# Row maxima that reach the second scores by a product with a selector instead of through DRAM

## The chip, the cores and the metric

The kernel runs on one core of a Trainium2 chip. The metric is the device time of one execution in microseconds. Five engines work side by side, each with an instruction queue of its own: TensorE (PE, with its weight loads shown apart as PEld), VectorE (DVE), ScalarE (ACT), GpSimd (POOL) and SyncE (SP, which here only issues transfers). They wait for each other through semaphores.

## The reference, cut to what matters

A transformer block over 16 batches of 256 tokens of width 256: a modulated layer norm, attention with 16 heads of 16 columns, a gated residual, a second modulated norm, and a mixture of 32 experts with 6 chosen per token and a shared one. What the change touches is the softmax of the attention:

```
q = q * cos(rot);  k = k * sin(rot)
scores = einsum('bshd,bthd->bhst', q, k) / sqrt(dh) * spiral_weight
attn = softmax(scores, axis=-1)
out = einsum('bhst,bthd->bshd', attn, v)
```

The softmax is taken with the row maximum subtracted before the exponential.

## The kernel before

The program has two parts one behind the other: `attention` (with the routing of tokens to experts) and `ffn`. Only `attention` is changed.

`attention` is a software pipeline over batches. In each step up to seven batches are in flight, called n0 to n6: n0 is normalised, n1 gets its projections q, k and v, n2 its first scores and maxima and the first part of its second scores, n3 the rest of its second scores and the products with v, n4 the output projection, the residual and the second norm, n5 the routing, n6 the scatter of rows to the experts. A step has 16 slots, one for each head (`i` on PE and ACT, `h` on DVE). The order of instructions on each engine is written out by hand by slot. The first steps and the last ones are unrolled; ten in between run in a loop.

q and k are split into a high and a low part. SP stores them to DRAM and loads them back stacked along the partitions, so that one product over the rows of the stack gives a score at nearly full precision: `q_st` and `k_st` hold, for each head, the parts at rows 0 to 31 and 48 to 79. The k part is loaded with its source broadcast over two. Rows 32 and 33 of `q_st` are for the negated row maxima (high and low part), and the same rows of `k_st` hold ones; the rest of the gap is zero.

Scores are computed twice. `scores1(n, h)` gives them with the query along the partitions (zeros at rows 32 and 33 of `q_st`); DVE reduces them to maxima (`mx`, L678). For each group of four heads, PE transposes the maxima (`transpose_max`, L915), ACT negates them into `nmx[:, g, 0]` (L532), DVE subtracts to get the low part (L685), ACT stores both to DRAM (`store_max`, L539) and loads them back as rows 32 and 33 of `q_st` (`load_max`, L546). `scores2(n, h)`, LAG = 9 slots after the first scores, gives the scores with the key along the partitions and the maximum already subtracted by the product itself (L892), ready for ACT's exponential (L519). It waits for `max_rows` at the first head of each group:

```
if h % HG == 0:
    pe.wait_ge(max_rows[h // HG], n.done(16))
```

Before each load of a stack, SP writes zeros to rows 32 and 33 of `q_st` (L285). SP's order in a step is: load x for n0 (L261) and for n4 (L264), the modulation rows (L268), stores of q and k (L278), then for each half of the heads the zero rows (L285), two loads of q (L292) and two of k (L298), with a wait for the landed stores in between; x1 (L303) and h2 (L306) are stored in between and at the end.

At slot 13 PE transposes z of n0 (L871) into the same PSUM bank that the third group's maxima use, so it waits for DVE's subtraction of that group. At slot 6 DVE adds the x loaded for n4 (L798).

Of the kernel before, what the change touches and what calls it, by code (L numbers as in the profile page):

```python
# [7 lines left out]
F32 = mybir.dt.float32  # L8
# [8 lines left out]
H, DH = 16, 16  # L17
# [22 lines left out]

PART_ROWS = (0, 48)
MAX_ROW = 32
GAP = PART_ROWS[1] - MAX_ROW - 2
STACK = 80
MAX_BANK = (0, 0, 1, 2)
# [62 lines left out]
def attention(nc, x, cT, wmod, wqT, wkT, wvT, woT, bq, bk, bv, bo, spiral, helix, gate_w, h2_dram, x1_dram, modr_dram,  # L108
              xs_dram, qk_dram, max_dram, ident, padt, wk_all, base, run):

    ctx = ExitStack()
    with ctx:
        def sb(name, shape, dt=F32):
            return ctx.enter_context(nc.sbuf_tensor(name, shape, dt))

        def sem(name):
            return ctx.enter_context(nc.semaphore(name))
# [18 lines left out]
        gw = sb("gw", [P, KD, E])  # L136
        ones_blk = sb("ones_blk", [2, S])
        zero_blk = sb("zero_blk", [GAP, S], F32R)

# [16 lines left out]
        mx = sb("mx", [P, TT, H])  # L156
        nmx = sb("nmx", [HG, NG, 2, S], F32R)
        pt = sb("pt", [P, 8, TT, S])
# [42 lines left out]
        names = """c_loaded mod_loaded w_loaded b_loaded ident_zero ident_done iota_int iota_done  # L201
            c_exp_done silu_c mod_ready mod_done mod_step rot_step trig_done wsplit bias_done blocks_set
            zeros_set consts_stored stacks_set v_ones moments_set
            ln_stats ln_aggr half_v seed rstd z_ready zT_ready h1_ready h1_lo_ready
# [13 lines left out]
        xs_stored = [sem(f"xs_stored{i}") for i in range(2)]  # L218
        max_stored = [sem(f"max_stored{i}") for i in range(NG)]
        max_rows = [sem(f"max_rows{i}") for i in range(NG)]  # L220
        block = ctx.enter_context(nc.Block())

        STACK_LOADS = 16 * (2 * len(PART_ROWS) + 1)

        @block.sync
        def _(sp):
# [3 lines left out]
            for i, w in enumerate((wqT, wkT, wvT, woT)):  # L230
# [11 lines left out]
                .then_inc(s["consts_stored"], 16)  # L242

            sp.wait_ge(s["zeros_set"], 1)
            for st, r0, blk in ((q_st, MAX_ROW + 2, zero_blk), (k_st, MAX_ROW + 2, zero_blk),
                                (k_st, MAX_ROW, ones_blk)):
                rows = GAP if blk is zero_blk else 2
                for i in range(2):
                    src = blk[0:rows] if blk is zero_blk else blk[0:rows, 0:S]
                    sp.dma_start(st[r0:r0 + rows, i].bitcast(F32),  # L250
                                 (src.bitcast(F32) if blk is zero_blk else src).unsqueeze(1)
                                 .broadcast_to([rows, H, S])).then_inc(s["stacks_set"], 16)

            def step(n0, n1, n2, n3, n4, n5, n6, m):
# [25 lines left out]
                for half in range(KD):  # L280
                    if n1:

                        ge(sp, s["scores2"], (n1.n - 1) * H - H // KD * (KD - 1 - half))
                        heads = slice(half * 8, (half + 1) * 8)
                        sp.dma_start(q_st[MAX_ROW:MAX_ROW + 2, n1.p, heads].bitcast(F32),  # L285
                                     zero_blk[0:2].bitcast(F32).unsqueeze(1).broadcast_to([2, 8, S]))\
                            .then_inc(stacked[n1.p][half], 16)
                        q_parts = qk_dram[n1.p, 0, :, :, heads].rearrange("j d h c -> (j d) (h c)")
# [31 lines left out]
        def _(pool):  # L320
# [7 lines left out]
            pool.wait_ge(s["iota_int"], 1)  # L328
            g.memset(ones_blk[:], 1.0).then_inc(s["blocks_set"], 1)
            pool.wait_ge(s["blocks_set"], 1)  # L330
            g.memset(zero_blk[:].bitcast(F32), 0.0).then_inc(s["zeros_set"], 1)
            g.tensor_copy(iota[:], iota_i[:]).then_inc(s["iota_done"], 1)
# [99 lines left out]
        def _(act):  # L432
# [13 lines left out]
            def step(n0, n1, n2, n3, n4, n5, n6, m):  # L446
# [9 lines left out]
                for i in range(H):  # L456
                    if n3 and i == 0:
                        negate_max(n3, 3)
                    if n2 and i in (4, 8, 12):
                        negate_max(n2, i // 4 - 1)  # L460
                    if n0 and i == 13:
# [4 lines left out]
                        affine(h1, ps_m[1], cm1[:, n0.p, LN_SCALE1:], cm1[:, n0.p, LN_SHIFT1:])  # L466
                    if n3 and i == 1:
                        store_max(n3, 3)
                    if n0 and i == 14:
                        ge(act, s["v_ready"], n0.n)  # L470
                        affine(h1_hi, ps_m[1], cm1[:, n0.p, LN_SCALE1:], cm1[:, n0.p, LN_SHIFT1:])\
                            .then_inc(s["h1_ready"], 1)
                    if n2 and i % 4 == 1 and i > 1:
                        store_max(n2, i // 4 - 1)
                    if n3 and i == 3:
                        load_max(n3, 3)
                    if n2 and i in (7, 11, 15):
                        load_max(n2, i // 4 - 1)
                    if n4 and i == 1:
# [48 lines left out]
            def negate_max(n, g):  # L528

                act.wait_ge(s["mxT_ready"], n.done(NG, g + 1))  # L530
                ge(act, max_stored[g], n.n * 16)
                a.activation(nmx[:, g, 0], ps_m[MAX_BANK[g]][0:HG].rearrange("p a c -> p (a c)")[:, 0:S], ACT.Copy,  # L532
                             scale=-1.0).then_inc(s["nmx_hi"], 1)

            def store_max(n, g):

                act.wait_ge(s["nmx_ready"], n.done(NG, g + 1))
                ge(act, max_rows[g], n.n * 16)
                act.dma_start(max_dram[g].rearrange("r j c -> j r c"), nmx[:, g].bitcast(F32))\  # L539
                    .then_inc(max_stored[g], 16)  # L540

            def load_max(n, g):
                act.wait_ge(max_stored[g], n.done(16))

                act.wait_ge(s["scores1"], n.done(H, HG * g + HG))
                act.dma_start(q_st[MAX_ROW:MAX_ROW + 2, n.p, HG * g:HG * g + HG].bitcast(F32), max_dram[g])\  # L546
                    .then_inc(max_rows[g], 16)

# [3 lines left out]
        def _(dve):  # L552
# [127 lines left out]
            def negate_max(n, g):  # L680

                bank = ps_m[MAX_BANK[g]][0:HG].rearrange("p a c -> p (a c)")[:, 0:S]
                ge(dve, max_stored[g], n.n * 16)
                dve.wait_ge(s["nmx_hi"], n.done(NG, g + 1))
                v.scalar_tensor_tensor(out=nmx[:, g, 1], in0=bank, scalar=-1.0, in1=nmx[:, g, 0].bitcast(F32),  # L685
                                       op0=ALU.mult, op1=ALU.subtract).then_inc(s["nmx_ready"], 1)
# [94 lines left out]
            def step(n0, n1, n2, n3, n4, n5, n6, m):  # L781
                for h in range(H):
# [46 lines left out]
                    if n3 and h == 0:  # L829
                        negate_max(n3, 3)  # L830
                    if n2 and h in (4, 8, 12):
                        negate_max(n2, h // 4 - 1)
# [6 lines left out]
        def _(pe):  # L839
# [34 lines left out]
            def scores1(n, h):  # L874

                if h % 8 == 0:
                    ge(pe, s["stacks_set"], 16 * 6)
                    pe.wait_ge(stacked[n.p][h // 8], (n.pair + 1) * STACK_LOADS)
                    ge(pe, s["modT_done"], 1)
                ge(pe, s["max_done"], n.n * H + h - 1)  # L880
                for i in range(TT):
                    ins = t.matmul(ps1[h % 2][:, i], q_st[0:STACK, n.p, h, i * P:(i + 1) * P], k_st[0:STACK, n.p, h],  # L882
                                   start=True, stop=True)
                ins.then_inc(s["scores1"], 1)

            def scores2(n, h):

                if h % HG == 0:
                    pe.wait_ge(max_rows[h // HG], n.done(16))
                ge(pe, s["probs"], n.n * H + h - 1)  # L890
                for i in range(TT):
                    ins = t.matmul(ps2[h % 2][:, i], k_st[0:STACK, n.p, h, i * P:(i + 1) * P], q_st[0:STACK, n.p, h],  # L892
                                   start=True, stop=True)
                ins.then_inc(s["scores2"], 1)
# [50 lines left out]
            def step(n0, n1, n2, n3, n4, n5, n6, m):  # L945
# [4 lines left out]
                for i in range(H):  # L950
# [4 lines left out]
                    if n4 and i == 3:  # L955
# [6 lines left out]
                        ins.then_inc(s["att_ready"], 1)  # L962
                    if n2 and i in (4, 8, 12):
                        transpose_max(n2, i // 4 - 1)
                    if n3 and i in (7, 11):
# [12 lines left out]
                    if i >= LAG and n2:  # L978
                        scores2(n2, i - LAG)
                    if n4 and i == 1:  # L980
                        pe.wait_ge(s["o_norm"], n4.done(2))
                        transposes(use(2, "o_lo_ready", n4.done()), o_n).then_inc(s["oF_ready"], 1)
# [522 lines left out]
def program(nc, x, cT, wmod, wqT, wkT, wvT, woT, bq, bk, bv, bo, spiral, helix, gate_w, wall, out):  # L1505
# [5 lines left out]
    qk_dram = nc.dram_tensor("qk_scratch", [2, 2, 2, DH, H, S], F32, kind="Internal").ap()  # L1511
    max_dram = nc.dram_tensor("max_scratch", [NG, 2, HG, S], F32, kind="Internal").ap()

    with ExitStack() as ctx:
# [5 lines left out]
        attention(nc, x, cT, wmod, wqT, wkT, wvT, woT, bq, bk, bv, bo, spiral, helix, gate_w, h2_dram, x1_dram,  # L1520
                  modr_dram, xs_dram, qk_dram, max_dram, ident, padt, wk_all, base, run)
        ffn(nc, wall, h2_dram, x1_dram, modr_dram, xs_dram, yk_dram, ident, padt, wk_all, base, run, out)
# [34 lines left out]
```

## Time and profile before

| what | value |
|---|---|
| time, median of 3 runs | 1385.29 us (1383.33 to 1385.69) |
| time of the profiled execution | 1390.39 us |
| its span, first to last instruction | 1388.7 us |
| PE, PEld busy | 983.5 us (71%), 879.3 us (63%) |
| DVE, ACT, POOL busy | 871.9 us (63%), 588.0 us (42%), 764.5 us (55%) |
| mean granted TensorE clock | 0.797 of 2.4 GHz |
| DMA, whole span | 223.35 MB, mean 161 GB/s |

Busy time is the time in which an engine executed at least one instruction; PE's is modelled from pipelined products. The shares are means over both parts of the program. The profiled execution is 5.1 us above the median of the three runs.

### The profile page before, as it was taken

What the parts mean: (1) busy time and instruction counts of PE and PEld (TensorE: products, weight loads), DVE (VectorE), ACT (ScalarE), POOL (GpSimd) and SP (SyncE); (2) the same over time, 40 slices, a digit from 0 to 9 for tenths busy, and PEclk for the clock granted to TensorE, in tenths of its full rate; (3) what the DMA queues carried; (4) which work ended last, traced back from release to release, by engine and by line L of the source; (5) the groups of instructions that cost most, each with busy time, mean ns of one, the idle gap of its engine ahead of it and who ended that gap; (6) DMA issues with size and microseconds to landing.
All of it is one profiled execution on the core that took longest, in us unless ns stands there. A gap on an engine that the chain in (4) does not pass through costs nothing. (4 is left out here: it accounts for less than half of the span.)

```text
span 1388.7 us, 25729 instructions
## 1 busy us (share of the span) xinstructions
PE 983.5 (71%) x7037; PEld 879.3 (63%) x7037; DVE 871.9 (63%) x2081; ACT 588.0 (42%) x1248; POOL 764.5 (55%) x1057
## 2 busy tenths in 40 slices
PE   4367887777878887777851017888999999856653
PEld 4356666666766676666541017788998999746653
DVE  5134565655665566565652206997887778649998
ACT  1234454545444445443320105666666666522220
POOL 4222236556565655655477104888888888822332
PEclk9667887887776777876665557999999999968886
DMA  5334444544455444445222595445555555357774
GB/s 132 96 102 115 129 121 143 157 152 153 146 163 152 142 153 154 149 147 159 95 94 98 220 314 180 145 156 177 179 173 175 184 177 177 88 196 272 255 264 151
DMA packets 137041, 223.35 MB, mean 161 GB/s; under 512 B 18367, under 2 KB 109673, under 8 KB 132844
## 3 DMA queue, kind: packets, MB, share of 16 engines
q1 hardware_dynamic: 110156, 165.74, 39.7%
q0 software_dynamic: 21408, 51.18, 9.9%
q10 hardware_dynamic: 5376, 5.25, 1.1%
q8 instruction: 43, 0.70, 0.2%
q14 instruction: 58, 0.48, 0.1%
HBM read 130.59 MB, written 98.10 MB: 165 GB/s over the span
## 5 line engine op out<-in xcount | busy, mean ns | idle before, releaser
L1421 PE MATMUL ps_gu<-x_hi,gu_s 128*96 128x256 f32 x1272 | 283.7, 308 | 62.9 <-DVE act L1402 54.9
L1188 POOL DMA_INDIRECT yk_scratch<-y_sb,ids x254 | 272.4, 1073 | 69.7 <-issue 52.5
L678 DVE TENSOR_REDUCE mx<-ps 128x2 f32<-128x512 f32 x256 | 175.0, 685 | 202.5 <-PE ps L882 202.2
L351 POOL DMA_INDIRECT xs_scratch<-rows,slot_u x192 | 191.7, 998 | 117.0 <-issue 102.6
L1421 PEld LDWEIGHTS ps_gu<-x_hi,gu_s 128*96 128x96 f32 x1272 | 202.5, 178 | 65.5 <-issue 50.7
L519 ACT ACTIVATE pt<-ps 128x512 f32<-128x512 f32 x256 | 151.4, 597 | 180.1 <-PE ps L892 134.9
L1421 PE MATMUL ps_gu<-x_lo,gu_s 128*96 128x256 f32 x636 | 189.6, 298 | 0.0
L892 PE MATMUL ps<-q_st,k_st 80*128 80x256 f32 x512 | 143.7, 371 | 51.0 <-DMA q_st<-max_scratch 50.2
L882 PE MATMUL ps<-k_st,q_st 80*128 80x256 f32 x512 | 140.5, 364 | 28.0 <-issue 22.0
L892 PEld LDWEIGHTS ps<-q_st,k_st 80*128 80x128 f32 x512 | 102.4, 248 | 78.7 <-DMA q_st<-max_scratch 49.0
L1435 PE MATMUL ps_x<-ident,xin 128*128 128x128 f32 x508 | 82.5, 286 | 79.8 <-DMA xin<-xs_scratch 66.2
L882 PEld LDWEIGHTS ps<-k_st,q_st 80*128 80x128 f32 x512 | 102.8, 247 | 46.5 <-issue 42.5
L1421 PE MATMUL ps_y<-wd_s,a_hi 96*128 96x256 f32 x636 | 121.2, 285 | 7.2 <-DVE a_lo L1405 5.1
L1338 DVE CAST gu_s<-wres 128x768 fp32r x127 | 74.1, 584 | 73.1 <-PE ps_gu L1421 65.5
L1435 PEld LDWEIGHTS ps_x<-ident,xin 128*128 128x128 f32 x508 | 57.1, 144 | 93.1 <-DMA xin<-xs_scratch 76.1
L1421 PEld LDWEIGHTS ps_gu<-x_lo,gu_s 128*96 128x96 f32 x636 | 113.1, 178 | 0.0
L1421 PEld LDWEIGHTS ps_y<-wd_s,a_hi 96*128 96x128 f32 x636 | 100.8, 195 | 7.8 <-DVE a_lo L1405 5.3
L1343 DVE TENSOR_TENSOR x_lo<-ps_x,x_hi 128x512 fp32r<-128x512 f32 x127 | 86.0, 677 | 29.0 <-ACT x_hi L1229 28.5
L378 POOL TENSOR_TENSOR qk_lo<-qk,qk_hi 128x512 fp32r<-128x512 f32 x32 | 40.9, 1277 | 97.5 <-ACT qk_hi L442 97.5
L1421 PE MATMUL ps_y<-wd_s,a_lo 96*128 96x256 f32 x318 | 89.8, 282 | 0.0
L1229 ACT ACTIVATE x_hi<-ps_x 128x512 fp32r<-128x512 f32 x127 | 74.6, 588 | 33.6 <-PE ps_x L1435 33.6
L1235 ACT ACTIVATE y_sb<-ps_y 128x512 f32<-128x512 f32 x127 | 74.3, 586 | 30.1 <-DMA yk_scratch<-y_sb,ids 27.6
(192 smaller groups left out, 2167.6 us busy)
## 6 DMA issues: line engine op xcount, KB each, us to landing
xin<-xs_scratch SPq DMA_DIRECT2D x127, 264.0 KB
wres<-yk_scratch SPq DMA_DIRECT2D x16, 1536.0 KB, 6.9
q_st<-qk_scratch SPq DMA_DIRECT2D x64, 256.0 KB
k_st<-qk_scratch SPq DMA_DIRECT2D x64, 256.0 KB
xs_scratch<-padt SPq DMA_DIRECT2D x33, 264.0 KB, 2.9
qk_scratch<-qk_hi SPq DMA_DIRECT2D x64, 128.0 KB
qk_scratch<-qk_lo SPq DMA_DIRECT2D x64, 128.0 KB
wres<-in_wall SPq DMA_DIRECT2D x1, 5120.0 KB, 27.5
```

What stands on the lines that cost most here:

```text
L351: g.indirect_dma_start(out=xs_dram, out_offset=bass.IndirectOffsetOnAxis(ap=slot_u[:, n.p, j, k:k + 1], axis=0), in_=rows[:, n.p, j, k], i ...
L519: a.activation(pt[:, h % 8], ps2[h % 2][:], ACT.Exp).then_inc(s["probs"], 1)
L678: v.tensor_reduce(mx[:, :, h], ps1[h % 2][:], axis=AX.X, op=ALU.max).then_inc(s["max_done"], 1)
L882: ins = t.matmul(ps1[h % 2][:, i], q_st[0:STACK, n.p, h, i * P:(i + 1) * P], k_st[0:STACK, n.p, h], start=True, stop=True)
L892: ins = t.matmul(ps2[h % 2][:, i], k_st[0:STACK, n.p, h, i * P:(i + 1) * P], q_st[0:STACK, n.p, h], start=True, stop=True)
L1188: g.indirect_dma_start(out=yk_dram, out_offset=bass.IndirectOffsetOnAxis(ap=ids[:, c % IB, i:i + 1], axis=0), in_=y_sb[:, c % YB, i], in_o ...
L1229: a.activation(x_hi[:, j % 2], ps_x[j % 2][:], ACT.Copy).then_inc(s["xhi_done"], 1)
L1235: a.activation(y_sb[:, c % YB], ps_y[c % 2][:], ACT.Copy).then_inc(s["y_done"], 1)
L1338: v.tensor_copy(gu_s[:, j % 2], expert(e)[:, :, 0:GU]).then_inc(s["gucp_done"], 1)
L1343: v.tensor_tensor(x_lo[:, j % 2], ps_x[j % 2][:], x_hi[:, j % 2].bitcast(F32), ALU.subtract)\
L1421: ins = t.matmul(out, a, b, start=start and i == 0, stop=stop and i == len(terms) - 1)
L1435: ins = t.transpose(ps_x[j % 2][:, k, i * P:(i + 1) * P], xin[:, j % XB, i, k * P:(k + 1) * P], ident[:])
```

## The change

The negated maxima no longer leave the chip's on-chip memory. `nmx` becomes one tile with 36 rows: the four high parts of a group at rows 0 to 3, the four low parts at rows 32 to 35, zeros between. A selector `sel` holds, for each of the four heads of a group, ones in that head's two rows. `scores2` is now two products into the same PSUM tile: the stack product, and `sel` of that head (36 rows by 128 columns) by `nmx` of the group (36 rows by 256 columns), which adds the same value to all keys. The stacks become 64 rows without gap, so the zero rows and the rows of ones go, with the six constant copies at the start and two zero copies per batch. ACT's store and load of maxima go (8 transfers per batch). The transposes of maxima move behind the second scores of their slot, and ACT's and DVE's work on them one slot later. POOL sets up `nmx` and `sel` at the start.

```
-PART_ROWS = (0, 48)
-MAX_ROW = 32
-GAP = PART_ROWS[1] - MAX_ROW - 2
-STACK = 80
+PART_ROWS = (0, 32)
+STACK = 64
+LO = 32
...
-            sp.wait_ge(s["zeros_set"], 1)
-            for st, r0, blk in ((q_st, MAX_ROW + 2, zero_blk), (k_st, MAX_ROW + 2, zero_blk),
-                                (k_st, MAX_ROW, ones_blk)):
...
-                        sp.dma_start(q_st[MAX_ROW:MAX_ROW + 2, n1.p, heads].bitcast(F32),
-                                     zero_blk[0:2].bitcast(F32).unsqueeze(1).broadcast_to([2, 8, S]))\
-                            .then_inc(stacked[n1.p][half], 16)
...
-            g.memset(ones_blk[:], 1.0).then_inc(s["blocks_set"], 1)
-            pool.wait_ge(s["blocks_set"], 1)
-            g.memset(zero_blk[:].bitcast(F32), 0.0).then_inc(s["zeros_set"], 1)
+            g.memset(nmx[:].bitcast(F32), 0.0).then_inc(s["nmx_set"], 1)
+            g.memset(sel_f[:], 0.0).then_inc(s["sel_step"], 1)
+            for j, low in enumerate((0, LO)):
+                pool.wait_ge(s["sel_step"], j + 1)
+                g.affine_select(out=sel_f[:], in_=sel_f[:], compare_op=ALU.not_equal, fill=1.0, base=-low,
+                                pattern=[[-1, HG], [0, P]], channel_multiplier=1).then_inc(s["sel_step"], 1)
+            pool.wait_ge(s["sel_step"], 3)
+            g.tensor_copy(sel[:], sel_f[:]).then_inc(s["sel_set"], 1)
...
# ACT and DVE, each
-                    if n2 and i in (4, 8, 12):
+                    if n2 and i in (5, 9, 13):
                         negate_max(n2, i // 4 - 1)
...
# ACT
-                    if n3 and i == 1:
-                        store_max(n3, 3)
-                    if n2 and i % 4 == 1 and i > 1:
-                        store_max(n2, i // 4 - 1)
-                    if n3 and i == 3:
-                        load_max(n3, 3)
-                    if n2 and i in (7, 11, 15):
-                        load_max(n2, i // 4 - 1)
...
             def scores2(n, h):
                 if h % HG == 0:
-                    pe.wait_ge(max_rows[h // HG], n.done(16))
+                    ge(pe, s["sel_set"], 1)
+                    pe.wait_ge(s["nmx_ready"], n.done(NG, h // HG + 1))
                 ge(pe, s["probs"], n.n * H + h - 1)
                 for i in range(TT):
-                    ins = t.matmul(ps2[h % 2][:, i], k_st[0:STACK, n.p, h, i * P:(i + 1) * P], q_st[0:STACK, n.p, h],
-                                   start=True, stop=True)
+                    t.matmul(ps2[h % 2][:, i], k_st[0:STACK, n.p, h, i * P:(i + 1) * P], q_st[0:STACK, n.p, h],
+                             start=True, stop=False)
+                    ins = t.matmul(ps2[h % 2][:, i], sel[:, h % HG], nmx[:, h // HG], start=False, stop=True)
                 ins.then_inc(s["scores2"], 1)
...
# PE: transpose_max(n2, i // 4 - 1) at i in (4, 8, 12)
-                    (ahead of the slot's other products and of scores2)
+                    (behind scores2 of the slot)
```

## Rows read from the trace of the kernel before

**Rows 1.** The page: the whole span.
```profile
span 1388.7 us, 25729 instructions
```

**Rows 2.** Window 300:600: busy us of PE, PEld, DVE, ACT, POOL; clock, DMA share, GB/s.
```profile
300.00:600.00 300.00, 240.67 (x1658) 203.28 (x1648) 184.50 (x500) 135.61 (x280) 178.12 (x271) 0.75 0.50 151
```

**Rows 3.** Waits of PE, 40 to 690 us: total, times, longest.
```profile
PE ps L892 <- DMA q_st<-max_scratch: 50.2, 36, 4.1
PE ps_m L915 <- DVE mx L678: 40.6, 17, 4.4
PE ps_m L871 <- DVE nmx L685: 28.0, 14, 2.3
PE ps L882 <- issue: 22.0, 8, 14.2
```

**Rows 4.** ACT in order of time, L483, which runs once a step: start, us.
```profile
253.28 0.60 ACT L483 ACTIVATE o_hi<-ps_m 128x512 fp32r<-128x512 f32 x1 [3.74 <-PE ps_m L871]
...
617.96 0.60 ACT L483 ACTIVATE o_hi<-ps_m 128x512 fp32r<-128x512 f32 x1 [2.79 <-PE ps_m L871]
```

**Rows 5.** Transfers, 0 to 700 us: queues (packets, MB, share), issues (KB, landing).
```profile
q1 hardware_dynamic: 45612, 74.38, 37.3%
q10 hardware_dynamic: 1024, 1.05, 0.5%
...
k_st<-qk_scratch SPq DMA_DIRECT2D x64, 256.0 KB
...
x<-in_x SPq DMA_DIRECT2D x15, 256.0 KB, 18.9
...
q_st<-max_scratch ACTq DMA_DIRECT2D x64, 8.0 KB
q_st<-zero_blk SPq DMA_DIRECT2D x32, 16.0 KB
```

**Rows 6.** Busy time of the engines in two short windows, columns as in rows 2.
```profile
460.00:462.00 2.00, 2.00 (x19) 1.95 (x18) 1.05 (x4) 2.00 (x6) 1.07 (x2) 1.00 0.13 53
56.00:58.00 2.00, 0.00 (x0) 0.00 (x0) 0.00 (x0) 0.00 (x0) 0.00 (x0) 0.50 0.13 53
```

**Rows 7.** Waits of DVE, 40 to 690 us.
```profile
DVE x L798 <- DMA x<-in_x: 28.8, 11, 3.9
```

**Rows 8.** SP's queue in order of time, at the start and in one step.
```profile
41.05 1.18 SPq L278 DMA_DIRECT2D qk_scratch<-qk_lo  x2
...
46.03 1.29 SPq L298 DMA_DIRECT2D k_st<-qk_scratch  x2
...
466.16 1.43 SPq L278 DMA_DIRECT2D qk_scratch<-qk_lo  x2
...
474.66 1.28 SPq L298 DMA_DIRECT2D k_st<-qk_scratch  x2
```

**Rows 9.** PE in order of time: start, us, line, count, idle before.
```profile
419.21 0.40 PE L882 MATMUL ps<-k_st,q_st 80*128 80x256 f32 x2
419.44 0.38 PE L915 MATMUL ps_m<-ident,mx 128*4 128x128 f32 x2
...
441.59 0.66 PE L871 MATMUL ps_m<-ident,z 128*128 128x128 f32 x4 [2.22 <-DVE nmx L685]
443.04 0.80 PE L892 MATMUL ps<-q_st,k_st 80*128 80x256 f32 x2 [0.79 <-DMA q_st<-max_scratch]
...
444.91 0.63 PE L892 MATMUL ps<-q_st,k_st 80*128 80x256 f32 x2
445.34 1.06 PE L941 MATMUL ps_m<-ident,o_sb 128*128 128x128 f32 x4
```

**Rows 10.** DVE in order of time, behind the subtraction of the third group.
```profile
441.54 0.67 DVE L678 TENSOR_REDUCE mx<-ps 128x2 f32<-128x512 f32 x1
```

**Rows 11.** POOL in order of time, at the start.
```profile
3.74 5.37 POOL L341 MEMSET rows<- 128x6336 f32 x1
...
20.38 0.20 POOL L366 TENSOR_TENSOR nt<-rs 128x4 f32<-128x4 f32 x1 [11.01 <-DVE rs L655]
```

More of the change, by code:

```diff
@@ L108, in attention @@
 def attention(nc, x, cT, wmod, wqT, wkT, wvT, woT, bq, bk, bv, bo, spiral, helix, gate_w, h2_dram, x1_dram, modr_dram,
-              xs_dram, qk_dram, max_dram, ident, padt, wk_all, base, run):
+              xs_dram, qk_dram, ident, padt, wk_all, base, run):
     ctx = ExitStack()
@@ L136, in attention @@
         gw = sb("gw", [P, KD, E])
-        ones_blk = sb("ones_blk", [2, S])
-        zero_blk = sb("zero_blk", [GAP, S], F32R)
+        sel_f = sb("sel_f", [LO + HG, HG, P])
+        sel = sb("sel", [LO + HG, HG, P], F32R)
         xs = sb("xs", [P, 2, TT, D])
@@ L156, in attention @@
         mx = sb("mx", [P, TT, H])
-        nmx = sb("nmx", [HG, NG, 2, S], F32R)
+        nmx = sb("nmx", [LO + HG, NG, S], F32R)
         pt = sb("pt", [P, 8, TT, S])
@@ L201, in attention @@
         names = """c_loaded mod_loaded w_loaded b_loaded ident_zero ident_done iota_int iota_done
-            c_exp_done silu_c mod_ready mod_done mod_step rot_step trig_done wsplit bias_done blocks_set
-            zeros_set consts_stored stacks_set v_ones moments_set
+            c_exp_done silu_c mod_ready mod_done mod_step rot_step trig_done wsplit bias_done sel_step
+            sel_set nmx_set consts_stored v_ones moments_set
             ln_stats ln_aggr half_v seed rstd z_ready zT_ready h1_ready h1_lo_ready
@@ L218, in attention @@
         xs_stored = [sem(f"xs_stored{i}") for i in range(2)]
-        max_stored = [sem(f"max_stored{i}") for i in range(NG)]
-        max_rows = [sem(f"max_rows{i}") for i in range(NG)]
         block = ctx.enter_context(nc.Block())
-        STACK_LOADS = 16 * (2 * len(PART_ROWS) + 1)
+        STACK_LOADS = 16 * 2 * len(PART_ROWS)
         @block.sync
@@ L242, in _ @@
                 .then_inc(s["consts_stored"], 16)
-            sp.wait_ge(s["zeros_set"], 1)
-            for st, r0, blk in ((q_st, MAX_ROW + 2, zero_blk), (k_st, MAX_ROW + 2, zero_blk),
-                                (k_st, MAX_ROW, ones_blk)):
[L247 to L252, printed above, removed]
             def step(n0, n1, n2, n3, n4, n5, n6, m):
@@ L530, in negate_max @@
                 act.wait_ge(s["mxT_ready"], n.done(NG, g + 1))
-                ge(act, max_stored[g], n.n * 16)
-                a.activation(nmx[:, g, 0], ps_m[MAX_BANK[g]][0:HG].rearrange("p a c -> p (a c)")[:, 0:S], ACT.Copy,
+                ge(act, s["nmx_set"], 1)
+                ge(act, s["scores2"], (n.n - 1) * H + HG * (g + 1))
+                a.activation(nmx[0:HG, g], ps_m[MAX_BANK[g]][0:HG].rearrange("p a c -> p (a c)")[:, 0:S], ACT.Copy,
                              scale=-1.0).then_inc(s["nmx_hi"], 1)
[L535 to L547, printed above, removed]
             steps(act.Fori, step)
@@ L682, in negate_max @@
                 bank = ps_m[MAX_BANK[g]][0:HG].rearrange("p a c -> p (a c)")[:, 0:S]
-                ge(dve, max_stored[g], n.n * 16)
                 dve.wait_ge(s["nmx_hi"], n.done(NG, g + 1))
-                v.scalar_tensor_tensor(out=nmx[:, g, 1], in0=bank, scalar=-1.0, in1=nmx[:, g, 0].bitcast(F32),
+                v.scalar_tensor_tensor(out=nmx[LO:LO + HG, g], in0=bank, scalar=-1.0, in1=nmx[0:HG, g].bitcast(F32),
                                        op0=ALU.mult, op1=ALU.subtract).then_inc(s["nmx_ready"], 1)
@@ L830, in step @@
                         negate_max(n3, 3)
-                    if n2 and h in (4, 8, 12):
+                    if n2 and h in (5, 9, 13):
                         negate_max(n2, h // 4 - 1)
@@ L876, in scores1 @@
                 if h % 8 == 0:
-                    ge(pe, s["stacks_set"], 16 * 6)
                     pe.wait_ge(stacked[n.p][h // 8], (n.pair + 1) * STACK_LOADS)
@@ L962, in step @@
                         ins.then_inc(s["att_ready"], 1)
-                    if n2 and i in (4, 8, 12):
-                        transpose_max(n2, i // 4 - 1)
                     if n3 and i in (7, 11):
@@ L979, in step @@
                         scores2(n2, i - LAG)
+                    if n2 and i in (4, 8, 12):
+                        transpose_max(n2, i // 4 - 1)
                     if n4 and i == 1:
@@ L1511, in program @@
     qk_dram = nc.dram_tensor("qk_scratch", [2, 2, 2, DH, H, S], F32, kind="Internal").ap()
-    max_dram = nc.dram_tensor("max_scratch", [NG, 2, HG, S], F32, kind="Internal").ap()
     with ExitStack() as ctx:
@@ L1520, in program @@
         attention(nc, x, cT, wmod, wqT, wkT, wvT, woT, bq, bk, bv, bo, spiral, helix, gate_w, h2_dram, x1_dram,
-                  modr_dram, xs_dram, qk_dram, max_dram, ident, padt, wk_all, base, run)
+                  modr_dram, xs_dram, qk_dram, ident, padt, wk_all, base, run)
         ffn(nc, wall, h2_dram, x1_dram, modr_dram, xs_dram, yk_dram, ident, padt, wk_all, base, run, out)
```

## The prediction

> **What bounds the kernel now.** I read the span and the engines' shares first, then who makes PE wait, then the period of a step, then the transfers. The profiled execution took 1390.39 us, of which 1388.7 are the span [rows 1]; the edit touches only the attention, which fills about the first 700 us. The first thing to see is that no engine is full there: between 300 and 600 us PE is busy 240.67 of 300 us, at a granted clock of 0.75 [rows 2]. Its waits come from four places [rows 3]: 50.2 us for the maxima coming back from DRAM (which the change removes), 40.6 us for DVE's maxima before the transposes of the maxima, 28.0 us for DVE's subtraction before the transposes of z, and 22.0 us in front of the first scores, where the wait is for stack loads.
>
> The step is regular: nine steps between 253.28 and 617.96 us [rows 4] give 364.68 / 9 = 40.5 us. PE's share of that is 0.802 x 40.5 = 32.5 us busy, 8.0 us idle. The question is what sets 40.5. The transfers answer it better than the engines do. A load of x, 256 KB, takes 18.9 us from issue to landing, while the queue shows 37.3% of 16 engines busy [rows 5]. In the windows where only a stack load of k runs, the DMA share is 0.13, which is 2 of 16, moving 53 GB/s [rows 6]. Its source is broadcast over two; such a load keeps two DMA engines busy and leaves fourteen idle. 256 KB at 53 GB/s is 4.9 us, four a step are 20 us, and everything else on the queue that needs those two engines stands behind them. So the x that DVE adds lands late (28.8 us of waits in 11 steps [rows 7]), and that is what makes the maxima after it late, hence the 40.6 us. And SP waits 7.1 us from the end of its k stores (466.16 + 1.43) until they have landed (474.66); at the start, with nothing queued, the same took 3.8 us (42.23 to 46.03) [rows 8]. I read the loop as held by two DMA engines, with PE close behind: a store could be issued some 7.1 - 3.8 = 3.3 us later and land as now. That 3.3 us is an estimate from these rows.
>
> **The change part by part.** *Removed waits.* Of 50.2 us, per batch 50.2 / 16 = 3.1 us of PE idle goes. The new wait of the second scores is for DVE's subtraction alone. For a group it is issued at the end of slot 5, 9 or 13, and the scores come four slots later, some 10 us, so it costs nothing; the cover is those four slots of PE work. Were it late, PE's whole queue would stand behind it, as behind the landing today.
>
> *Added products.* 32 a batch, 256 columns each. A score product of 80 rows is paced at 0.215 us in the stretches at the lower clock level, 1.2 GHz (444.91 to 445.34 for two), and 0.115 at 2.4 GHz (419.21 to 419.44) [rows 9]. A product of 36 rows isn't in the trace; by rows alone it could be 36/80 of that, 0.05, and at most 0.215. I take the full column price, since weight loads and rows are hidden in these pitches: at clock 0.75, 0.115 / 0.75 = 0.153. That is 4.9 us a batch (1.7 to 6.9). The Trainium skill speaks against the change here: "TensorE: Matmul & The Clock Gate", section "Why this matters for your kernels", says that a product over 32 rows takes as long as one over 128; by that rule two more rows in the stack were free and the separate product pays in full, and the sum would be the one I use.
>
> *Removed transfers.* 64 stores and 64 loads of maxima cost 0.5% of 16 engines over 700 us, 56 us, or 3.5 us of engine time a batch; 32 zero copies of 16 KB, at the queue's price of 37.3% x 16 x 700 / 74.38 = 56 us a MB, cost 29 us, 1.8 a batch [rows 5]. Spread over 16 engines these 5.3 us are worth 0.3 us a step, all on the two busy engines 2.65. One of the two zero copies goes out while SP waits for the stores anyway, and the maxima's store leaves from four partitions, not two. I take 1.5, in the upper half, since zero copies and reloads have two rows, as the broadcast has. The Trainium skill, "DMA: Bandwidth & Descriptors", section "Why a DMA increments its semaphore by 16 and not by 1", says that the slowest dimensions set how many engines a copy uses, the lowest-numbered ones; the 0.13 agrees, and by it the two-row copies would sit on the same two engines.
>
> *Moved work.* DVE's subtraction for the third group now follows the reduction of slot 13 (0.67 us [rows 10]) where it was ahead of it, so the transposes of z wait longer: +0.67, less the score pair and its products that now run ahead of the transposes of maxima, net about +0.5 on 2.22. The wait of 0.79 just behind it [rows 9] goes. ACT's negation goes one slot later, behind one exp of 0.6 us; DVE's next waiter is a full slot away, so nothing. ACT issues 8 transfers fewer a batch and no longer blocks its exps on landings; PE hardly waits for exps, so nothing. SP issues 2 fewer; SP waits at its next stop anyway, so nothing but at the start.
>
> *Start.* SP's six constant copies go; the next load it issues has a wait ahead of its use. POOL gets two memsets, two selects and a copy of 36 rows. From a memset of 6336 elements in 5.37 us I estimate 0.5 to 1 us for each, 4 us in all; POOL sits idle 11.01 us before its first Newton step [rows 11], which hides it. Without the cover it would be +4. The zero copy ahead of the first stack load is worth 0.4.
>
> *The sum.* Two paths close a step. The DMA path gets 1.5 shorter. The PE path runs from the landing of x to the issue of the k stores; from the transposes of maxima in slot 8 to the projection of k in slot 2 there are 9 heads of second scores, 18 products, 18 x 0.153 = 2.75, +0.5 for z, -0.8 for the wait behind it: +2.45, against 3.3 of room, so the step can shrink by 0.85. The smaller gain decides: -0.85 (from 18 x 0.115 = 2.1 to 18 x 0.215 = 3.9 it is -1.5 to +0.3). There are 15 steps with stack loads: -12.8. The last batch has no loads behind it and pays 4.9 - 3.1 = +1.8 on PE; start -0.4. Together -11: 1390.4 becomes 1379, and on the scale of the median, 1385.29, **1374 us**.
>
> **Rivals.**
> *PE becomes the bound (slower).* PE's busy time would be 32.5 + 4.9 = 37.4, plus a z wait of 2.7: 40.1 a step, 0.4 short of today's. If a product costs over (40.5 - 32.5 - 2.7) / 32 = 0.166 us, the step grows. At 0.19, with more of them at the lower level, 41.3: 15 x 0.8 + 3 = +15, 1400; all at 0.215, +29. For it: a busy PE at 0.75; against it: the clock falls behind idle stretches, and these shrink.
> *The clock rises.* In the rows the lower level stands behind waits: after the 2.22 us before the transposes of z a pair takes 0.43 (444.91), where it took 0.23 at 419.21 [rows 9]. If the wait for the maxima goes and the stretch stays at the upper level, PE leaves the path and the DMA relief is all that counts, at 1.5 to 2.2 a step: -23 to -33, about 1357. The same page of the Trainium skill, section "Loop structure matters more than you think", says that products kept back to back stay at the upper clock; the rows here show both levels in each step. Against it: the wait for z stays and even grows, and x stays late.
> *The removed wait was covered.* If the two engines don't hold the step, and PE's removed 3.1 us a batch and its added 4.9 meet idle time behind x, only the last batch changes: within 2 us of now, 1386.
>
> **How the numbers follow.** The forecast has 0.45, PE as the bound 0.25, the clock 0.18, no change 0.12. About 0.2% (2.8 us) is what a measurement of this kernel tells from no change. Faster: most of the forecast's case (0.41) and the clock's (0.18), 0.59; within 0.2%: 0.15, from the case of no change and the edges of others; slower 0.26. The likeliest case alone spans 15 x -1.5 to 15 x +0.3, with the tail 1363 to 1392. For 8 in 10 I take 1357 to 1397, which leaves out the far parts of the PE case and of the clock's.
>
> **What would show it.** Right: the steps between 250 and 620 us at about 39.7; no PE wait for maxima; the sel product's pitch equal to the scores'; the z wait near 2.7; x still landing over 15 us after issue. The removed transfers' price shows in SP's wait for the k stores, which shrinks from 7.1. Wrong: PE over 90% busy with steps over 41 (rival one); a granted clock above 0.85 (rival two); a step of 40.5 with PE's idle time only moved (rival three). A wait at slots 9, 13, 1 or 5 for DVE's subtraction would show a cost I put at nothing.

## The result and the profile after

The changed kernel took 1460.41 us (median of 4 runs, 1459.39 to 1470.67), the kernel before 1385.49 us on the same chip (4 runs, 1383.33 to 1391.94). The ratio is 1.0549 [1.0491, 1.0608]: 75 us slower, where 11 us faster was forecast. The profiled execution took 1460.17 us. First the page of the changed kernel: its span, and the busy us and instructions of each engine.

```profile
span 1458.4 us, 26461 instructions
...
PE 1149.0 (79%) x7549; PEld 973.6 (67%) x7549; DVE 866.1 (59%) x2081; ACT 594.0 (41%) x1248; POOL 766.4 (53%) x1060
```

The window 300 to 600 us of the changed kernel, columns as in [rows 2]:

```profile
300.00:600.00 300.00, 281.06 (x1647) 216.47 (x1648) 155.00 (x436) 123.53 (x251) 155.37 (x225) 0.71 0.43 131
```

PE was busy 240.67 of 300 us before [rows 2] and is busy 281.06 now, at a lower granted clock, while DVE, ACT and POOL each do less in the same time. The step's length follows from one ACT instruction that runs once a step, as in [rows 4]; here are its first and last in the stretch, in the changed kernel's order of time:

```profile
271.83 0.60 ACT L464 ACTIVATE o_hi<-ps_m 128x512 fp32r<-128x512 f32 x1 [4.88 <-PE ps_m L838]
...
687.88 0.60 ACT L464 ACTIVATE o_hi<-ps_m 128x512 fp32r<-128x512 f32 x1 [4.88 <-PE ps_m L838]
```

These are nine steps: 416.05 / 9 = 46.2 us, where it was 40.5. PE's part of it is 281.06 / 300 x 46.2 = 43.3 us, where it was 32.5. So PE's waits can't be the cause. They went down, as the list of waits of PE says (40 to 760 us of the changed kernel; columns as in [rows 3]):

```profile
PE ps_m L838 <- DVE nmx L652: 32.6, 14, 2.5
PE ps L848 <- DMA k_st<-qk_scratch: 18.1, 4, 14.0
PE ps_m L883 <- DVE mx L646: 9.9, 14, 1.7
```

Of the four waits of [rows 3], the one for the maxima from DRAM (50.2 us) is gone, and no wait of the second scores for DVE's subtraction stands in its place. The one ahead of the transposes of maxima fell from 40.6 to 9.9 us, and the one ahead of z rose from 28.0 to 32.6. The transfers had room too: the load of x landed 14.0 us after its issue instead of 18.9, and the queue of the maxima (q10 in [rows 5]) has no row (transfers of the changed kernel, 0 to 770 us):

```profile
q1 hardware_dynamic: 44016, 72.87, 32.7%
...
x<-in_x SPq DMA_DIRECT2D x15, 256.0 KB, 14.0
```

What fills PE is seen only in its order of time. Two stretches of the changed kernel, the first at 1.2 GHz and the second at 2.4 GHz; columns are start, us, engine, line, tiles, shapes (the first number is the rows of the product) and count. L859 is the stack product of the second scores, L861 the product with the selector, L823 a projection, L838 a transpose, L874 the product with v, L883 a transpose of maxima.

```profile
452.72 0.41 PE L823 MATMUL ps_m<-h_lo,w_hi 128*128 128x256 f32 x1
452.94 0.41 PE L823 MATMUL ps_m<-h_hi,w_lo 128*128 128x256 f32 x1
...
453.58 0.41 PE L823 MATMUL ps_m<-h_hi,w_lo 128*128 128x256 f32 x1
453.92 0.58 PE L859 MATMUL ps<-q_st,k_st 64*128 64x256 f32 x1
454.30 0.41 PE L861 MATMUL ps<-nmx,sel 36*128 36x256 f32 x1
454.52 0.41 PE L859 MATMUL ps<-q_st,k_st 64*128 64x256 f32 x1
454.73 0.41 PE L861 MATMUL ps<-nmx,sel 36*128 36x256 f32 x1
455.07 1.11 PE L838 MATMUL ps_m<-ident,o_n 128*128 128x128 f32 x4
...
459.35 0.41 PE L823 MATMUL ps_m<-h_hi,w_lo 128*128 128x256 f32 x1
459.69 0.38 PE L859 MATMUL ps<-q_st,k_st 64*128 64x256 f32 x1
459.92 0.28 PE L861 MATMUL ps<-nmx,sel 36*128 36x256 f32 x1
460.04 0.28 PE L859 MATMUL ps<-q_st,k_st 64*128 64x256 f32 x1
460.17 0.28 PE L861 MATMUL ps<-nmx,sel 36*128 36x256 f32 x1
460.37 1.07 PE L874 MATMUL ps_o<-pt,v_aug 128*32 128x256 f32 x16
...
464.62 0.28 PE L861 MATMUL ps<-nmx,sel 36*128 36x256 f32 x1
464.82 0.38 PE L883 MATMUL ps_m<-ident,mx 128*4 128x128 f32 x2
```

Read the starts, not the durations. Projections of 128 rows follow each other at 0.21 to 0.22 us (452.72 to 452.94), and products of 64 and 36 rows follow each other at the same pace (454.30, 454.52, 454.73). Where 128 rows are followed by 64, the next start comes after 0.34 us (453.58 to 453.92) and the one behind it after 0.38 (453.92 to 454.30): 0.13 + 0.17 = 0.30 us more for one switch. Where 36 are followed by 128 it is 0.34 again (454.73 to 455.07). At 2.4 GHz the pace is 0.12 to 0.13 (459.92 to 460.17), and the first product behind the switch keeps the next away for 0.23 (459.69 to 459.92); the switch back takes 0.20 (464.62 to 464.82). The 0.20 ahead of the products with v (460.17 to 460.37) is no such gap: they start 0.21 to 0.22 behind products of 68 and 80 rows in e1 below. That is some 0.08 + 0.11 = 0.19 us for a switch. No idle time is shown in front of any of them: PE's records overlap, since their ends are modelled, and these gaps count as busy. Before, the stacks' 80 rows and the transposes' and projections' 128 stood beside each other without a gap: 0.23 and 0.43 for a pair [rows 9].

The records of the same nine steps hold 38 switches a step between products of up to 64 rows and products of more, 23 at 2.4 GHz and 15 at 1.2. With both gaps at every switch that is an estimated 23 x 0.19 + 15 x 0.30 = 8.9 us a step; with the gap ahead alone, 23 x 0.08 + 15 x 0.13 = 3.8. The truth lies between, since not every switch has both gaps in full: behind a switch back to transposes there is less (the four at 455.07 take 1.11 us together, four before took 1.06, 445.34 in [rows 9]), and the 7 to and from the products with v have no gap ahead.

### The profile page after: what moved, and what is told of

The parts are those of the page before. It is cut to its first block and busy times, and to the rows that moved or that the text cites. A ratio compares the mean times of both kernels' runs of the same rounds, so it can differ in the third digit from the quotient of the medians.

```text
span 1458.4 us, 26461 instructions
## 1 busy us (share of the span) xinstructions
PE 1149.0 (79%) x7549; PEld 973.6 (67%) x7549; DVE 866.1 (59%) x2081; ACT 594.0 (41%) x1248; POOL 766.4 (53%) x1060
## 5 line engine op out<-in xcount | busy, mean ns | idle before, releaser
L1389 PE MATMUL ps_gu<-x_hi,gu_s 128*96 128x256 f32 x1272 | 288.7, 312 | 56.3 <-DVE act L1370 47.3
L1389 PEld LDWEIGHTS ps_gu<-x_hi,gu_s 128*96 128x96 f32 x1272 | 206.2, 181 | 58.9 <-issue 44.1
L859 PE MATMUL ps<-q_st,k_st 64*128 64x256 f32 x512 | 176.1, 356 | 0.6 <-ACT pt L500 0.6
L861 PE MATMUL ps<-nmx,sel 36*128 36x256 f32 x512 | 159.3, 324 | 0.0
L848 PE MATMUL ps<-k_st,q_st 64*128 64x256 f32 x512 | 141.2, 363 | 18.6 <-DMA k_st<-qk_scratch 18.1
L859 PEld LDWEIGHTS ps<-q_st,k_st 64*128 64x128 f32 x512 | 118.3, 231 | 36.5 <-issue 32.1
L848 PEld LDWEIGHTS ps<-k_st,q_st 64*128 64x128 f32 x512 | 93.8, 227 | 68.6 <-issue 44.2
L861 PEld LDWEIGHTS ps<-nmx,sel 36*128 36x128 f32 x512 | 120.5, 235 | 0.0
```

The lines of the kernel that those rows point to most:

```text
L861: ins = t.matmul(ps2[h % 2][:, i], sel[:, h % HG], nmx[:, h // HG], start=False, stop=True)
L1389: ins = t.matmul(out, a, b, start=start and i == 0, stop=stop and i == len(terms) - 1)
```

## The experiments

The theory: a change from a product of up to 64 rows to one of more, or back, costs PE some 0.2 to 0.3 us, and the change shrank the stacks from 80 rows to 64. The rivals: the added products cost more than a column price; the clock alone fell; the wait for z and its place in DVE's order hold the step.

**Padding the rows back (e1_rows68).** The changed kernel with 16 zero rows between the halves of the stacks again, set once at the start, and the selector's second half at row 64. Same products, same transfers in the loop, same order; only the rows differ, 64 and 36 against 80 and 68.

```
-PART_ROWS = (0, 32)
-STACK = 64
-LO = 32
+PART_ROWS = (0, 48)
+GAP = 16
+STACK = 80
+LO = 64
...
+            for st in (q_st, k_st):
+                for i in range(2):
+                    sp.dma_start(st[32:32 + GAP, i].bitcast(F32), zero_blk[:].bitcast(F32).unsqueeze(1)
+                                 .broadcast_to([GAP, H, S])).then_inc(s["stacks_set"], 16)
```

> The changed kernel, but with the selector's product over 68 rows (low parts at row 64) and the stack over 80 again (gap rows zero, set once at the start), so that every product next to a 128-row one also reaches beyond row 64. Theory of the switch (going from a product within 64 rows to one over more, or back, opens a gap of about 0.1 to 0.28 us, some 36 times a step, about 5 us): the step falls from 46.2 to about 41 us and the time from 1460 to about 1385 to 1400. Rival (the 512 products themselves fill PE): the step stays above 45 and the time above 1445.

Measured: 1364.22 us (1359.91 to 1367.19), ratio to the kernel before 0.9803 [0.9748, 0.9859]. That is 96 us less than the changed kernel by rows that carry zeros, and below the 1385 to 1400 expected. PE in order of time, its weight loads (PEld), the window and the load of x, each of this kernel:

```profile
440.09 0.41 PE L871 MATMUL ps<-nmx,sel 68*128 68x256 f32 x1
440.30 0.41 PE L869 MATMUL ps<-q_st,k_st 80*128 80x256 f32 x1
440.51 0.41 PE L871 MATMUL ps<-nmx,sel 68*128 68x256 f32 x1
440.73 0.63 PE L858 MATMUL ps<-k_st,q_st 80*128 80x256 f32 x2
441.15 0.41 PE L832 MATMUL ps_m<-h_hi,w_hi 128*128 128x256 f32 x1
```

```profile
440.09 0.33 PEld L869 LDWEIGHTS ps<-q_st,k_st 80*128 80x128 f32 x1
440.30 0.33 PEld L871 LDWEIGHTS ps<-nmx,sel 68*128 68x128 f32 x1
```

```profile
300.00:600.00 300.00, 258.95 (x1976) 225.33 (x1975) 192.62 (x529) 143.67 (x296) 190.95 (x282) 0.84 0.51 157
```

```profile
x<-in_x SPq DMA_DIRECT2D x16, 256.0 KB, 17.6
```

Each product starts 0.21 us behind the one before it, also from 80 rows to 128 (440.73, two products, 441.15). The weights for the product that starts at 440.30 are loaded from 440.09, under its predecessor. Between this kernel's steps at 249.38 and 598.65 us lie nine steps of 38.8 us, of which PE is busy 258.95 / 300 x 38.8 = 33.5, with the products that keep it busy for 43.3 us in the changed kernel. Set beside the same pairs of products in this kernel, at the same clock level, the starts in the changed kernel's nine steps come some 6 us a step later around the switches (an estimate from the two traces: 4.3 ahead of the first product and 1.7 behind it). Of the 9.8 us between the kernels what is left goes with the clock, 0.84 here and 0.71 there.

**The selector alone short (e7_stack80_sel36).** The changed kernel with the stacks padded to 80 rows as above, but LO = 32, so that the selector's product has 36 rows. Now each selector product stands between longer ones.

> The changed kernel with the stack back over 80 rows and only the selector's product within 64 rows (36). Theory of the switch: now each of the 32 selector products a step stands between two products of more rows, with a gap of 0.09 to 0.13 us on either side: 6 to 8 us a step, slower than the changed kernel, 1460 to 1500. Rival (the stack's 64 rows are what costs, the selector's 36 rows nothing): 1365 to 1385.

Measured: 1705.92 us (1704.40 to 1707.62), ratio 1.2297 [1.2255, 1.2339], far above the expectation. PE in order of time, its weight loads and the window:

```profile
442.70 0.41 PE L869 MATMUL ps<-q_st,k_st 80*128 80x256 f32 x1
443.05 0.58 PE L871 MATMUL ps<-nmx,sel 36*128 36x256 f32 x1
443.56 0.58 PE L869 MATMUL ps<-q_st,k_st 80*128 80x256 f32 x1
444.07 0.58 PE L871 MATMUL ps<-nmx,sel 36*128 36x256 f32 x1
```

```profile
443.05 0.29 PEld L871 LDWEIGHTS ps<-nmx,sel 36*128 36x128 f32 x1 [0.22 <-issue]
443.56 0.29 PEld L869 LDWEIGHTS ps<-q_st,k_st 80*128 80x128 f32 x1 [0.22 <-issue]
```

```profile
300.00:600.00 300.00, 293.85 (x1258) 205.27 (x1261) 119.78 (x329) 93.83 (x191) 116.16 (x163) 0.58 0.30 98
```

A switch ahead of every product gives 0.51 us a product where e1 has 0.21, the 0.30 of a single switch again. The weight rows say how: behind a switch the weights of the next product are no longer loaded under its predecessor; the load starts with the product's own record and 0.22 us after the load before it had ended. PE counts as busy for 98% of the window and gets through 1258 products, against 1976 in e1. The expectation had priced a switch by its first gap alone, and had left out that the weight load loses its cover.

**The other one long (e9_stack64_sel68).** The changed kernel with `LO = 64` alone: stacks of 64 rows, selector of 68.

> The changed kernel with only the selector widened to 68 rows, the stack still over 64. Theory of the switch: the stack's products of both scores now stand beside 68-row and 128-row products everywhere, some 64 to 80 switches a step: 1470 to 1520, slower than the changed kernel. Rival (the selector's 36 rows are what costs): 1365 to 1400.

Measured: 1792.07 us (1787.09 to 1798.04), ratio 1.291 [1.2862, 1.2958], again far above. It doesn't matter which of the two is the short one. More rows in the selector made this kernel 332 us slower than the changed one, so the count of rows is not the price; what stands beside what is.

**The switch without the change (e2_first64, e3_first66).** The kernel before, with its maxima and ones at rows 64 and 65 and stacks of 66 rows. The first scores need only the first 64 rows, so their product can be cut to 64 (e2) or keep 66 (e3). One constant, `ROWS1`, is the whole difference between the two.

```
-PART_ROWS = (0, 48)
-MAX_ROW = 32
-STACK = 80
+PART_ROWS = (0, 32)
+MAX_ROW = 64
+STACK = 66
+ROWS1 = 64   # e2; 66 in e3
...
-                    ins = t.matmul(ps1[h % 2][:, i], q_st[0:STACK, n.p, h, i * P:(i + 1) * P], k_st[0:STACK, n.p, h],
+                    ins = t.matmul(ps1[h % 2][:, i], q_st[0:ROWS1, n.p, h, i * P:(i + 1) * P], k_st[0:ROWS1, n.p, h],
```

> The kernel before, with the stack's parts at rows 0 to 63, the maxima rows at 64 and 65, and the first scores over 64 rows only (second scores over 66). No selector at all. Theory of the switch: a switch on either side of the first scores in each of 16 slots, 32 times 0.1 to 0.28 us, 3 to 6 us a step, of which some fills PE's idle 8 us: 1405 to 1445. Rival (rows don't matter): the same time as its twin over 66 rows, near 1385.

> The twin: the same layout, first scores over 66 rows. Both theories: within 8 us of the kernel before, 1378 to 1392. One line differs between the twins, so their difference is the price of the switch alone.

Measured: e2 1439.37 us (1426.52 to 1447.30), ratio 1.0368 [1.0307, 1.0430], in the range expected; e3 1397.43 us (1391.07 to 1401.84), ratio 1.0050 [1.0023, 1.0076]. The windows of e2 and of e3:

```profile
300.00:600.00 300.00, 282.93 (x1539) 212.58 (x1537) 164.33 (x463) 131.45 (x269) 167.93 (x248) 0.66 0.45 139
```

```profile
300.00:600.00 300.00, 240.05 (x1626) 202.55 (x1625) 182.95 (x496) 136.68 (x284) 177.85 (x261) 0.75 0.48 150
```

Two rows fewer in one product cost 42 us and take PE from 240.05 to 282.93 us busy, with no selector in the kernel at all. This tells the theory from the rival of dear products: no product was added. e3 itself came out 0.5% above the kernel before, where 1378 to 1392 was expected. PE is as busy as in [rows 2] but gets through fewer products (1626 for 1658), and e3's nine steps from 251.52 to 623.75 us are 41.4 us each, where it was 40.5; why isn't shown.

**The broadcast loads (e4_spread).** The kernel before, with each broadcast load of k cut into two loads of 16 rows: the same bytes, twice the issues, no broadcast source.

```
-                            sp.dma_start(k_st[r0:r0 + 2 * DH, n1.p, heads].bitcast(F32),
-                                         k_part.unsqueeze(0).broadcast_to([2, DH, 8 * S]))\
-                                .then_inc(stacked[n1.p][half], 16)
+                            for c in range(2):
+                                sp.dma_start(k_st[r0 + DH * c:r0 + DH * (c + 1), n1.p, heads].bitcast(F32), k_part)\
+                                    .then_inc(stacked[n1.p][half], 16)
```

> The kernel before, with each broadcast load of k cut into two loads of 16 rows. Theory of the prediction (two DMA engines hold the step of the kernel before): x lands in under 10 us instead of 18.9, PE's wait for maxima before their transposes falls from 40.6 to under 15 us, and the time falls by 20 to 45 us, to 1340 to 1365. Rival (PE held the step and transfers were hidden): within 5 us of 1385, the waits only moved.

Measured: 1322.14 us (1320.35 to 1329.55), ratio 0.9518 [0.9460, 0.9577]: 68 us less, more than the 20 to 45 expected. The load of x, and two of PE's waits (40 to 690 us), of this kernel:

```profile
x<-in_x SPq DMA_DIRECT2D x16, 256.0 KB, 3.2
```

```profile
PE ps L892 <- DMA q_st<-max_scratch: 57.5, 25, 6.1
...
PE ps_m L915 <- DVE mx L678: 15.9, 18, 1.2
```

x lands 3.2 us after its issue, not 18.9, and the wait for DVE's maxima falls from 40.6 to 15.9 us, where under 15 was expected. The wait that the change removes is even larger here, 57.5 us against 50.2, and the kernel is 5% faster: what held the step were the two DMA engines. While the first stack loads run and PE stands idle (50 to 52 us of this kernel), the DMA share is 0.94 at 155 GB/s, where it was 0.13 at 53 [rows 6]. The Trainium skill, "DMA: Bandwidth & Descriptors", section "Why a DMA increments its semaphore by 16 and not by 1", lets a copy's slowest dimensions set how many engines it uses; the share, 0.13 (2 of 16) with the broadcast over two and 0.94 without, agrees. The landing of x alone would not tell: it is 3.0 us in e7 too, where the loads are broadcast but a step takes some 61 us.

The 68 us are not all in the steps. From its first L483 (the instruction of [rows 4]) to its last, the kernel before takes 712.19 - 137.25 = 574.9 us, e4 649.97 - 118.75 = 531.2: 43.7 us less, at the upper end of the 20 to 45. Another 18.5 us are won ahead of the first (118.75 instead of 137.25), where PE's longest wait for stack loads falls from 14.2 us [rows 3] to 6.5, and some 5 behind the last. The granted clock rose as well, to 0.83 between 300 and 600 us where it was 0.75 [rows 2]; no run tells its share from that of the loads.

**Both (e5_rows68_spread, and again as e5b_twin), and the changed kernel with the loads cut (e6_after_spread).** The edit of e4 on e1, and on the changed kernel.

> The selector over 68 rows and the stack over 80, with the loads of k cut as in the spread kernel before. Theory (with the switches and the two held DMA engines gone, PE's own work sets the step; the selector adds about 4 us of PE a step and saves the waits for maxima, 57.5 us in the spread kernel before): 1305 to 1325, at or a little below the spread kernel before (1322). Rival (the selector's added work is the larger): 1330 to 1350.

> The 68-row kernel with the cut loads once more, as the twin of the two runs beside it on the same chip: 1285 to 1297.

> The changed kernel as it is (stack over 64 rows, selector over 36) with the loads of k cut in two. If the switches make PE the bound of the changed kernel, as the 68-row kernel suggests, freeing the two DMA engines gives nothing there: x lands in under 6 us instead of 14.0, and the time stays within 10 us of 1460. Rival (transfers still hold part of its step): 1400 to 1440.

Measured: e5 1291.73 us (1287.36 to 1296.71), ratio 0.9304 [0.9267, 0.9341], and in the second set, on another chip, 1278.02 us (1274.46 to 1289.37), 0.9228 [0.9180, 0.9276]: both below what was expected, 1305 to 1325 and 1285 to 1297. e6 1447.01 us (1445.44 to 1449.70), ratio 1.0434 [1.0401, 1.0468]. Cutting the loads gives 68 us on the kernel before and over 70 on e1, and 13 on the changed kernel, a little over the 10 expected. There x lands 3.2 us after issue, and yet e6's nine steps from 256.08 to 674.52 us are 46.5 us each, as long as the changed kernel's 46.2; the gain lies ahead of the first of L464, at 122.82 us instead of 136.73. So PE holds that step, and the DMA engines don't. Both e4 and e5 beat the two kernels that the study began with, and e5 is 30 to 44 us below e4: with cut loads and zero rows the change itself pays.

**One more product (e8_twice on e1, e11_spread_twice on e5).** A second selector product, whose selector is all zeros, is added to every tile of the second scores: 512 products of 68 rows, which add zeros and bring no switch.

```
+                    t.matmul(ps2[h % 2][:, i], zsel[:], nmx[:, h // HG], start=False, stop=False)
```

> The selector over 68 rows and the stack over 80, with one more product of 68 rows by a zero selector per score tile (it adds zero). It doubles the selector's PE work: 32 more products a step at 0.12 to 0.21 us are 4 to 6 us. If PE sets the step of the 68-row kernel (1364), 15 steps give +50 to +75; if two DMA engines still hold it, PE's idle 5 us takes most of it, +10 to +30: 1374 to 1394. The latter is what the forecast's reading says.

> The 68-row kernel with the cut loads and one more product by a zero selector per score tile. With DMA off the path, PE should show the product's price: 512 products at 0.12 to 0.21 us are 61 to 108 us; if the granted clock rises with the added work, as it did from 0.84 to 0.88 in the kernel with the product twice and uncut loads, part is given back: 1320 to 1360. Rival (something else holds the step by now): within 10 us of 1292.

Measured: e8 1370.61 us (1365.96 to 1376.73), ratio 0.9898 [0.9853, 0.9942], below the 1374 to 1394 expected: 6 us more than e1 by the medians, some 13 by the ratios to the kernel before, which was measured anew beside each. e11 1363.39 us (1362.15 to 1367.33), ratio 0.9834 [0.9801, 0.9868], 85 us more than its twin e5b, a little above the 1320 to 1360 expected. The windows of e8 and of e11:

```profile
300.00:600.00 300.00, 270.81 (x2205) 242.23 (x2204) 194.88 (x521) 142.04 (x292) 188.35 (x278) 0.88 0.51 154
```

```profile
300.00:600.00 300.00, 281.43 (x2167) 250.75 (x2166) 186.77 (x505) 142.62 (x294) 182.87 (x262) 0.82 0.57 148
```

The same 512 products cost 6 to 13 us where the two DMA engines hold the step, and 85 / 512 = 0.167 us each where PE does. That is near the 0.153 the prediction took for one. Some of it goes with the clock, which was expected to rise: in this window it is 0.82 in e11 and 0.89 in e5b. The added products are not what made the changed kernel slow.

**DVE's order (e10_z_early).** e5 with the third group's subtraction back ahead of the reduction (`h in (5, 9, 12)` for `(5, 9, 13)`), which the change had moved.

> The 68-row kernel with the cut loads, and DVE's subtraction for the third group back at the end of slot 12, ahead of the reduction of slot 13, as in the kernel before. The move was costed at +0.5 us a step in the forecast. If it lies on PE's path: the wait for z falls from 2.6 to about 2.1 us and the time by 5 to 10 us against its twin. Rival (another wait takes its place): within 3 us of the twin.

Measured: 1275.94 us (1274.44 to 1282.81), ratio 0.9209 [0.9172, 0.9245], against 1278.02 of its twin: 2 us, less than either's spread, though the wait for z fell from 2.79 to 2.10 us in most steps. The moved subtraction costs nothing that can be measured here.

## Why the prediction was wrong

**The step that failed** is the term of the added products: "I take the full column price, since weight loads and rows are hidden in these pitches", and with it the stacks' change from 80 rows to 64, which stands in no term at all. The pitch itself was right. What was missing is the place of the products: with 64 and 36 rows they stand among products of 128, and each step holds 38 switches, 3.8 to 8.9 us of gaps (some 6 by pairs) that were in no term, and a lower clock with them. PE went from 32.5 to 43.3 us a step, where 37.4 was forecast, and held the step at 46.2, where 39.65 was. e1 takes these switches away, and e2 puts switches into the kernel before; the times went down by 96 us and up by 42 us. So this cause is shown, not only argued.

The Trainium skill, "TensorEngine Tiling (Array Packing)", section "Key Properties", says that a change of tiling mode, not just of the tile, drains TensorE; under "Tiling Modes" it lists a mode of 64 rows, and under "When to Use Tiling" it ties that mode to a contracted dimension of up to 64. The traces agree, with 0.51 us a product against 0.21 at 1.2 GHz: 36 and 64 rows go together, 66, 68 and 80 go with 128, and the price lies between the two kinds. That the gap is this drain, no run here shows by itself. The rule of the Trainium skill that the prediction cited ("TensorE: Matmul & The Clock Gate", "Why this matters for your kernels"), that a product over few rows takes as long as one over many, agrees as well: 0.21 us for 36, 64, 68, 80 and 128 rows.

**The wait for the maxima** went, and the new wait for the subtraction never showed, as forecast.

**The two DMA engines** held the step of the kernel before, as forecast: e4 is 68 us faster. Their relief by the change can only be seen in e1, where the step is 38.8 us; the forecast had 40.5 - 0.85 = 39.65, and its time of 1374 us stands beside the 1364 of e1. That they lie so close is in part luck: e1's clock is 0.84, the sum had it at 0.75, and no run separates the relief from the clock in those 1.7 us. x still lands 17.6 us after issue there, over the 15 named. In the changed kernel PE took the step over.

**SP's wait** for its k stores shrank, as forecast, and further than the 1.5 us of relief. In the changed kernel's order of time on SP:

```profile
465.53 1.17 SPq L265 DMA_DIRECT2D qk_scratch<-qk_lo  x2
...
469.43 1.32 SPq L282 DMA_DIRECT2D k_st<-qk_scratch  x2
```

From 466.70 to 469.43 are 2.7 us, where it was 7.1 [rows 8]. Steps differ, and the changed kernel's had grown to 46.2 us under the same stack loads; the fairer measure is e1, whose step didn't grow. There the wait is 5.2 us at the median of the 16 batches, against 6.8 before (and 3.6 in the changed kernel): 1.6 less, near the 1.5.

**The wait for z** is 2.50 us in the changed kernel's step at 484.29, where about 2.7 was forecast; in e1 and e5b it is 2.8; e10 says that its place costs nothing.

**The rivals.** PE did become the bound, with over 90% busy and steps over 41 us, as that rival's sign said, but not by its mechanism. It had all products at the lower level as its far end, 0.215 us each and +29 us; 75 us lay outside it and outside the range. The clock's rise is what e1 shows in part: 0.84 against 0.75, and e5 goes to 0.87. (The page that the prediction calls the same for this rival is "TensorE: Matmul & The Clock Gate" of the Trainium skill.) In the changed kernel it fell to 0.71. The rival of a covered wait has no case left: e4, whose edit does no more than relieve the two engines, moved the time.

## What to carry to other kernels

Before a small product is added or a stack is shrunk, write down the rows of the products next to it: if they come to lie on the other side of 64, pad with zero rows, which cost nothing in a product (0.21 us for 36 as for 80), and count the switches by their starts, since the profile books their gaps as busy time. A broadcast source is to be looked at for how many DMA engines it leaves at work. What an added instruction costs depends on what holds the step: the same 512 products were 6 to 13 us behind the DMA engines and 85 us on PE.

## What the runs showed of the hardware

That one switch costs more than a product (0.30 against 0.21 us at 1.2 GHz, 0.19 against 0.12 at 2.4) was not expected, nor that more than half of it (0.17 of 0.30) falls behind the first product, in the record where the weight load has lost its cover. The granted clock did not follow PE's busy share: 0.84 at 86% in e1, 0.71 at 94% in the changed kernel, 0.58 at 98% in e7. The share counts the gaps of the switches as busy, and each kernel with switches ran at a lower clock than its twin without them (0.71 and 0.84, 0.66 in e2 and 0.75 in e3); whether the gaps bring the clock down, or something that comes with them, was not tried and stays open. So does why e3 is 0.5% above the kernel before.
